# Small fp32 products added to TensorE's waits around a routing chain

## What was changed

Products whose result nobody reads are issued on TensorE at six places: 6 at attention's begin, ahead of the wait for `made`; 8, 10, 14 and 20 in the routing chain, each behind the chain's own products and ahead of the next wait; and 6 at the begin of the expert stage, behind the wait for VectorE's first fill and ahead of the first transposes. They write `acc[1][2]` in the attention phase and `gate_ps` in the expert stage.

```diff
         def _(pe):
+            for _ in range(6):
+                pe.matmul(acc[1][2][0:P, 0:P], ident, ident, start=True, stop=True)
             pe.wait_ge(made, 11)
...
+            idle = acc[1][2]
+
+            def keep_going(n):
+
+                for _ in range(n):
+                    pe.matmul(idle[0:P, 0:P], below[:, :], ones[:, :], start=True, stop=True)
+
             pe.wait_ge(once, 48)
...
             route(T - 1)
+            keep_going(8)
             pe.wait_ge(both_summed, 2)
             pe.matmul(count_ps[0:P, 0:E], ones[:, :], before[:, T - 1, :], start=True, stop=False)
             pe.matmul(count_ps[0:P, 0:E], ones[:, :], picked[:, T - 1, :], start=False, stop=True).then_inc(placed, 1)
             ranks(T - 2, T, place_ps[1])
+            keep_going(10)
...
             ins.then_inc(mapped, 1)
+            keep_going(14)
             pe.wait_ge(filled_share_ready, 1)
...
             ins.then_inc(shared, 1)
+            keep_going(20)
...
             pe.sem_inc(x_turned, 1)
+            for _ in range(6):
+                pe.matmul(gate_ps[:, 0:128], ident[:, :], ident[:, :], start=True, stop=True)
             turn_x(0)
```

## The program it belongs to

```python
# attention: h = x @ W
e = exp(-leaky_relu(al[src] + ar[dst], 0.1))
h_prime = segment_sum(e[:, None] * h[dst], src) / (segment_sum(e, src)[:, None] + EPS)
x = x + elu(h_prime)
# mixture of experts on the normed x
topk_w, topk_idx = top_k(softmax(normed @ router_weight.T), 2)
combine = one_hot(topk_idx) * (topk_w / sum(topk_w))
for e in range(8):
    hidden = silu(gate_e(normed)) * up_e(normed)
    moe_out = moe_out + combine[e] * (hidden @ down_e.T)
x = x + clip(alpha, -0.5, 2.0) * moe_out
```

## Baseline

| | before |
|---|---|
| measured time, median of three | 1592.74 us |
| the profiled execution's own time | 1592.77 us |
| its span in the trace | 1590.8 us |
| mean granted clock of TensorE | 0.968 |
| TensorE busy (products) | 1491.6 us, 94% |
| TensorE weight loads | 1261.8 us, 79% |
| VectorE busy | 652.5 us, 41% |
| ScalarE busy | 435.5 us, 27% |
| GpSimd busy | 411.8 us, 26% |

### Profiler output for the unedited kernel

One profiled execution on the slowest core, in us unless ns is written; L12 is line 12 of the kernel. 1 busy time (PEld: TensorE's weight loads), 2 busy tenths in 40 slices (PEclk: granted clock), 3 DMA queues, 4 the chain that ended last, 5 costly groups with the idle time before them and its releaser, 6 DMA issues. The chain is left out here.

```text
span 1590.8 us, 24351 instructions
## 1 busy us (share of the span) xinstructions
PE 1491.6 (94%) x7523; PEld 1261.8 (79%) x7524; DVE 652.5 (41%) x1351; ACT 435.5 (27%) x678; POOL 411.8 (26%) x524
## 2 busy tenths in 40 slices
PE   4999999999999999999999999899984999979995
PEld 3677777777888877777788888899983999979995
DVE  8777741000231320001644756565557425452411
ACT  3222231000221210000210321345552546452321
POOL 1000001111137842222322000245331234333322
PEclk9999999999999999999999999999985999989998
DMA  5444476334384475443632410344453748675333
GB/s 177 126 141 140 128 240 196 97 99 128 113 266 169 144 229 161 134 140 124 207 105 78 134 42 23 87 126 116 124 185 108 232 110 266 189 221 138 83 85 73
DMA packets 66380, 225.99 MB, mean 142 GB/s; under 512 B 20853, under 2 KB 21705, under 8 KB 64155
## 3 DMA queue, kind: packets, MB, share of 16 engines
q1 hardware_dynamic: 48084, 159.37, 31.9%
q0 software_dynamic: 9856, 35.66, 9.4%
q10 hardware_dynamic: 8388, 30.29, 5.9%
HBM read 148.36 MB, written 76.93 MB: 142 GB/s over the span
## 5 line engine op out<-in xcount | busy, mean ns | idle before, releaser
L874 PE MATMUL dense_own<-wh,dense_xt 128*125 128x512 f32 x480 | 192.0, 400 | 0.0
L875 PE MATMUL dense_own<-wl,dense_xt 128*125 128x512 f32 x480 | 189.7, 395 | 0.0
L876 PE MATMUL dense_own<-wh,dense_xt 128*125 128x512 f32 x480 | 189.6, 395 | 0.0
L367 DVE TENSOR_TENSOR dense_y<-dense_own,dense_mean 125x512 f32<-125x512 f32 x40 | 25.9, 686 | 322.4 <-PE dense_own L410 302.7
L408 PE MATMUL dense_own<-wh,dense_xt 128*125 128x512 f32 x320 | 127.2, 397 | 3.0 <-DVE wl L199 3.0
L410 PE MATMUL dense_own<-wh,dense_xt 128*125 128x512 f32 x320 | 126.6, 396 | 0.0
L409 PE MATMUL dense_own<-wl,dense_xt 128*125 128x512 f32 x320 | 126.4, 395 | 0.0
L876 PEld LDWEIGHTS dense_own<-wh,dense_xt 128*125 128x125 f32 x480 | 89.0, 185 | 22.9
L874 PEld LDWEIGHTS dense_own<-wh,dense_xt 128*125 128x125 f32 x480 | 88.9, 185 | 21.8
L875 PEld LDWEIGHTS dense_own<-wl,dense_xt 128*125 128x125 f32 x480 | 89.1, 186 | 21.5
L332 ACT ACTIVATE dense_mean<-dense_agg,const_dinv 125x512 f32<-125x512 f32 x36 | 22.8, 684 | 303.2 <-PE dense_agg L402 297.7
(11 more groups left out here) (350 smaller groups left out, 3544.4 us busy)
## 6 DMA issues: line engine op xcount, KB each, us to landing
dense_xt<-xt SPq DMA_DIRECT2D x20, 1000.0 KB, 5.7
expert_up_raw<-in_gate_up_t SPq DMA_DIRECT2D x16, 1056.0 KB, 5.2
xt<-neigh_xt SPq DMA_DIRECT2D x10, 1000.0 KB, 5.9
xt<-dense_xt SPq DMA_DIRECT2D x10, 1000.0 KB, 4.3
dense_x<-x SPq DMA_DIRECT2D x20, 448.0 KB
const_raw<-in_w_self ACTq DMA_DIRECT2D x16, 512.0 KB, 7.5
expert_down_raw<-in_down_t SPq DMA_DIRECT2D x16, 512.0 KB, 6.0
expert_up_raw<-in_gate_up_t SPq DMA_DIRECT2D x8, 704.0 KB
```

The lines of the kernel that those rows point to most:

```text
L367: dve.tensor_tensor(d.y[:, j * H:(j + 1) * H], d.own[u][j][0:P, :], d.mean[j][:, :], ALU.add).then_inc(self.y_ready, 1)
L874: pe.matmul(d.own[u][j][0:P, :], d.xt[u][:, 0, k, :], d.wh[:, k, cols], start=k == 0, stop=False)
L875: pe.matmul(d.own[u][j][0:P, :], d.xt[u][:, 0, k, :], d.wl[:, k, cols], start=False, stop=False)
L876: return pe.matmul(d.own[u][j][0:P, :], d.xt[u][:, 1, k, :], d.wh[:, k, cols], start=False, stop=k == K - 1)
```

## Timing with the edit

About level: a run takes 0.34% more time than it did.

The changed kernel took 1598.97 us (median of six runs, 1598.32 to 1600.3), against 1593.07 us for the kernel before (median of six, the three known ones among them). The ratio is 1.0034, with a 95% interval of 1.0023 to 1.0044: 5.4 us slower (3.7 to 7.0); the two medians lie 5.9 us apart. Applied to the 1592.74 us on which the prediction stands, the ratio gives 1598.2 us: at the upper end of the forecast range, whose likeliest case was no change. The execution in the trace took 1600.26 us, 1.3 us above its median.

A forecast was written before the change was run, and what follows sets the result against it. TensorE was taken to set the pace in attention and the expert stage, VectorE's routing chain between them. Attention +0.6, routing +0.6 and expert stage about +0.3 summed to +1.5 us: 1594.2 us, range 1589.8 to 1598.8.

The forecast's parts named there:

- likeliest case: Whole kernel: +1.5 us, below what counts as a change; chance of same 0.60, slower 0.27, faster 0.13.
- three places: Net costs forecast at attention's begin (+0.6 us), in the routing chain (+0.6) and in the expert stage (about +0.3).
- this length: Expert stage: six fills ahead of the transposes, with no wait of their own, add 2.6 us at the lower clock.
- the transposes would halve: Expert stage: the transposes of 1.94 us could halve because the fills bring the clock back.
- the gate products would start at the higher clock: Expert stage: gate products, at full clock only in slice 1232 to 1234 before, would save about 2.1 us.
- Routing: Routing chain: eight fills move it by +1.1 us, faster small products return perhaps 0.5; net +0.6 us.
- the last twenty products fit their wait: End of routing: twenty fills need 8.6 us at worst and have a wait of 8.92 us.
- Attention: Attention's begin: six fills run some 1.7 us beyond the wait, a sooner clock gives back 1.1; net +0.6 us.

## Afterwards

### Why the prediction was right on the costs and wrong on what comes back

The forecast was 1594.2 us, 1.5 us slower and most likely called no change; the kernel became 5.4 us slower (3.7 to 7.0), which is 1598.2 us on the forecast's scale. That this lies in the range of 1589.8 to 1598.8 us is owed to the width of the range; the sum of +1.5 us was too small. The forecast summed three places.

**The main cause is the six products at the begin of the expert stage.** They stand ahead of the first transposes, which could have started at that moment, so their length is added to the critical path. The changed trace has 7.20 us from TensorE's first instruction of the stage to the first gate product, the trace before 4.53: +2.67 us. Put alone into the kernel before they cost 2.7 us (1.1 to 4.3); taken alone out of the changed kernel they leave it 2.1 us above the kernel before (0.6 to 3.5) instead of 5.4. The forecast had this length right (2.6 us). What failed is the next step: it took back 2.3 us, for a net of +0.3, because the transposes would halve and the gate products would start at the higher clock. In the changed trace nothing came back. The transposes took 1.91 us instead of 1.94, and the gate products started at a granted clock of 0.50; the higher clock came 4.85 us behind the first of them, where it had been 4.27. Between transposes and gate products lie 2.59 us in which TensorE waits for the split rows. The forecast named this wait and still counted most of the gain.

**That it was the position, one run shows.** With the same six products moved behind the transposes, into those 2.59 us, the first gate product came 4.54 us into the stage instead of 4.53, the clock came back during the second gate product, and gate and up took 8.09 us instead of 9.83. The whole kernel then took 0.9998 of the time before (0.9987 to 1.0009): the cost is gone, and a gain is not shown. In front of ready work the products are only work.

The Trainium skill's page "TensorE: Matmul & The Clock Gate", in the section "Part 1: The HAM clock gate", says that the clock follows how busy TensorE has been recently and that the same kernel meets a different number of slow products from run to run. The traces agree in part: kernels with the same code in this stage differ (with the six products in front of the transposes, gate and up took 10.00 us in one and 9.29 in another; without them 9.57 to 10.32), but the two traces of the unaltered kernel lie close together (9.83 and 9.75).

**Routing was right in mechanism.** Eight products were put ahead of the counts, into a wait too short for them, and ended 1.07 us after VectorE's sums were there (forecast 1.1). The clock then came back (0.65 in the slice 1206 to 1208), the small products behind it ran faster, and the stage ended 0.35 us late in the changed trace (forecast 0.6). The routing products alone left the time at a ratio of 1.0000 (0.9989 to 1.0010). A chain that VectorE sets has little for a faster TensorE to give. One thing the forecast overlooked: it checked that the last twenty products fit their wait, at 8.6 us at worst. They ran at the higher clock and took 4.6 us, TensorE then stood idle for 5.16 us, and the clock fell in that stretch (0.97 in the slice 1226 to 1228, 0.50 in the next). So the expert stage, which began at 1229.36, began at the lower clock after all. Whether more products there would have held the clock was not tried.

**Attention came out larger than forecast, though within the spread, and the cause stays open.** The forecast was +0.6 us; the six products alone cost 1.8 us (0.3 to 3.2), which does not exclude 0.6. At the phase's begin the mechanism held: in the three traces with these products the first attention product came 1.5 to 1.7 us later (forecast 1.7), and the score rows, which TensorE computes some 7 us into the phase, 0.31, 0.33 and 1.09 us later (forecast 0.6), as the clock rose sooner or later. The rest arises 50 us into the phase, where the forecast had no term: TensorE waits 2.6 us for a token, the clock falls there or soon after, and from the router products there to the next transposes it took 9.7 us in these traces and 8.1 in both of the unaltered kernel, but also 9.5 to 9.6 in three kernels that differ only behind attention. From the phase's begin to the last router products, the three traces took 171.7, 171.7 and 172.4 us, the two of the unaltered kernel 169.8 both times, and those three 172.1. So the products are not needed for the longer form, and no trace with them shows the shorter one. One figure speaks for chance from execution to execution: the kernel with the routing products alone has the longer form in its trace, 2.4 us more, and yet the median time of the kernel before. And executions of the unaltered kernel spread over 7 us on one chip (1590.5 to 1597.6). Whether the products make the longer form more frequent was not settled.

**Ahead of all added products** lie 2.86 us of the 7.4 by which the spans of the changed trace and the first trace before differ: the attention phase began that much later. The two traces of the unaltered kernel differ by 1.35 us there, and all eight traces spread from 1010.0 to 1012.9, so this is not put down to the change. Without that part the changed trace is 4.5 us longer: 1.95 in attention, 0.35 in routing, 2.67 at the expert stage's begin, and -0.4 behind it.

### What to carry to other kernels

Before filling an engine's wait, ask what ends the wait at that place: behind a barrier or a first-fill semaphore the next work may be ready, and each filler then costs its full length. Price the filler at the lower clock, where it starts, and again at the higher, to which it may rise, and let it end just before the wait does: twenty products that ended 5.16 us early had lost the clock again when the next work came. Of the places tried, only the 2.59 us between the transposes and the gate products paid at once, by 1.7 us in one trace; in the time of the whole kernel no gain is shown. Do not count a returned clock as won while an idle stretch lies between the filler and the work that is to profit.

### What the runs showed of the hardware

The granted clock can rise while TensorE stands idle and fall while it works. With only the six products at the expert stage's begin added, TensorE worked from 1229.06 until about 1233.7 at a granted clock of 0.50, stood idle until 1236.26, and the clock rose in that idle stretch (0.94 in the slice 1234 to 1236). It fell in the midst of the gate products at about 1237.6, and they went from 0.32 to 0.50 us each. And one wait of 2.6 us, the same in length in every trace, is followed by router products of 1.91 us in the two traces of the unaltered kernel and of 2.42 to 3.53 us in the other six.
